# Half copies on GpSimd one run of scatters ahead, and stage blocks closed without a GpSimd drain

## The chip, the cores and the metric

The kernel runs on one core of a Trainium2 chip. Its time is the device time of one execution in microseconds (us); the numbers given are medians over runs. The engines are TensorE (PE; its weight loads are listed as PEld), VectorE (DVE), ScalarE (ACT), GpSimd (POOL) and SyncE (SP, which issues most plain transfers). A `q` behind an engine's name, as in POOLq, means its sequencer: the part that reads the instruction list, waits for semaphores and hands work to the engine.

## What is computed

The reference is one macaron block over 16 sequences of 512 tokens with 128 features: half a feed-forward layer, an attention layer, half a feed-forward layer, each behind a layer norm and added to x. The feed-forward layer has a shared expert and 8 routed ones, of which each token takes its best two.

```
x = x + 0.5 * ffn(layernorm(x))
x = x + attention(layernorm(x))
x = x + 0.5 * ffn(layernorm(x))

ffn(x): scores = x @ router                 # 8 experts, the best two of each token
        gate   = sigmoid(score)             # 0 for the experts not taken
        shared = (silu(x @ w_in_sh.T) * (x @ w_sw_sh.T)) @ w_out_sh.T
        routed = sum over e of (silu(g*x @ w_in[e]) * (g*x @ w_sw[e])) @ w_out[e]
        return shared + routed
```

## The kernel before

The program is five stages, each written as one `nc.Block()`: inside a block the five engines run lists of their own and meet through semaphores; at its end all five join before the next block begins. The join goes through GpSimd: the other engines report, GpSimd collects the reports and releases all.

**Stage 1** (line 316) normalises x in 16 blocks of 4 tiles of 128 tokens, routes each token, and runs the shared expert. For each block VectorE writes the normalised rows into the first of two payload copies, `PAY[:, b % 4, 0]` (`norm`, semaphore `normed`), writes gate and destination into both (`gate`, `gated`) and the row numbers into `POS` (`dve_place`, `placed`). GpSimd copies the first payload into the second in two halves of two tiles (line 404, semaphore `pay1`) and scatters the rows to the DRAM table `pairs` by indirect transfers, one for each tile and choice, so 8 for a block and 128 in the stage (line 411). `norm(b)` waits until the scatters of block b - 4 have landed, as there are four payload buffers.

**The experts' stages** (line 754, run twice, as stages 2 and 4) read `pairs` in 71 tiles of 256 rows, sorted by expert, and GpSimd scatters each tile's results back to DRAM with two indirect transfers (line 820).

**Stage 3** (line 922) adds the routed results to x (GpSimd: `total`, line 968, and `added`, line 973, eight blocks ahead of the scatters), runs attention, and normalises, routes and scatters for the second feed-forward layer. Here GpSimd's part of a block is `second(b, h)`, the half copies (lines 980 and 982), and `scatter(b, j)`, two indirect transfers for one tile (line 992). There are three payload buffers. After the loop VectorE builds the table of tiles for the experts.

**Stage 5** (line 1448) adds the routed results and stores the output; it has no indirect transfers.

Before it leaves its block in stages 1 to 4, GpSimd waits on the semaphores of all its scatters (lines 420, 823, 1009).

GpSimd's loop in stage 1 is:

```
for b in range(NB):
    for h in range(2):
        if h == 0: pool.wait_ge(k["normed"], b + 1)
        pool.tensor_copy(<second half h>, <first half h>).then_inc(k["pay1"], 1)
        if h == 0:
            pool.wait_ge(k["gated"], b + 1)
            pool.wait_ge(k["placed"], b + 1)
        pool.wait_ge(k["pay1"], 2 * b + h + 1)
        <4 indirect scatters of half h>
```

Of the kernel before, what the change touches and what calls it, by code (L numbers as in the profile page):

```python
# [15 lines left out]
BT = 4  # L16
TOPK = 2
# [22 lines left out]
def macaron(nc, batch, wq, bq, wk, bk, wv, bv, wo, bo, router, w_in_sh, w_out_sh, w_sw_sh,  # L40
            w_in_e, w_sw_e, w_out_e, out):
    B, S, D = batch.shape
# [3 lines left out]
    NB = T // BT  # L46
# [17 lines left out]
    RB = 4  # L64
# [9 lines left out]
    pairs = nc.dram_tensor("pairs", [E * CAP + DUMMY * 2 * P, ROW], F32).ap()  # L74
# [3 lines left out]
    with ExitStack() as ctx:  # L78
        def sb(name, shape, dt=F32, mem=ctx):
            return mem.enter_context(nc.sbuf_tensor(name, shape, dt))  # L80
# [57 lines left out]
        POS = sb("POS", [P, RB, BT, TOPK], U32)  # L138
# [15 lines left out]
        scattered1 = sems("scattered1_", RB)  # L154
# [158 lines left out]
                sp.dma_start(pairs[ds(row, 2 * P), :].rearrange("(h p) r -> p h r", p=P), pad_rows[:, 2 * e:2 * e + 2, :]).then_inc(k["padded"], 16)  # L313
            sp.wait_ge(k["padded"], 16 * E * (ffn + 1))

        with ExitStack() as mem, nc.Block() as block:
            PAY = sb("PAY1", [P, RB, TOPK, BT, ROW], mem=mem)
            XT1 = XTR[:, 0:RB * W].rearrange("p (r w) -> p r w", r=RB)
            XTH = sb("XTH1", [P, RB, W], F32R, mem=mem)
# [43 lines left out]
            @block.gpsimd  # L363
            def _(pool):
                st = Steps(pool, pool_s)
                for m, v in ((ident, 0.0), (before, 1.0), (ones, 1.0), (eps_c, EPS)):
                    ins = pool.memset(m[tuple(slice(None) for _ in m.shape)], v)
                    if m is not eps_c:
                        st.did(ins)
                ins.then_inc(k["prep_done"], 1)  # L370
                st.settle()
                st.did(pool.affine_select(out=ident[:, :], in_=ident[:, :], compare_op=ALU.not_equal, fill=1.0,
                                          base=0, pattern=[[-1, P]], channel_multiplier=1))

                st.did(pool.affine_select(out=before[:, :], in_=before[:, :], compare_op=ALU.is_gt, fill=0.0,
                                          base=0, pattern=[[1, P]], channel_multiplier=-1))
                st.did(pool.iota(ints[:, E:2 * E], pattern=[[1, E]], base=0, channel_multiplier=0))
                st.did(pool.iota(ints[:, 0:E], pattern=[[CAP, E]], base=0, channel_multiplier=0))
                st.did(pool.iota(dest[:, :, :], pattern=[[N, TOPK], [P, T]], base=0, channel_multiplier=1))
                st.settle()  # L380
                st.did(pool.tensor_copy(expert_no[:, :], ints[:, E:2 * E]))
                st.did(pool.tensor_copy(region[:, :], ints[:, 0:E]))
                st.did(pool.tensor_copy(next_row[:, :], ints[:, 0:E]))
                st.settle()
                pool.memset(pad_rows[:, :, :], 0.0).then_inc(k["prep_done"], 1)
                pool.wait_ge(k["prep_done"], 2)
                st.did(pool.iota(ints[:, :], pattern=[[P, 2 * E]], base=PADS + 2 * E * P, channel_multiplier=1))
                st.settle()
                pool.tensor_copy(pad_rows[:, :, D:D + 1].bitcast(I32), ints[:, :].unsqueeze(2)).then_inc(k["consts"], 1)
                st.did(pool.memset(upto[:, :, :], 1.0))  # L390
                st.did(pool.iota(tile_i[:, :], pattern=[[1, NTAB]], base=0, channel_multiplier=0))
                for u in range(SLOTS):
                    st.did(pool.memset(places[:, u:u + 1], float(E ** u)))
                st.settle()
                st.did(pool.affine_select(out=upto[:, :, :], in_=upto[:, :, :], compare_op=ALU.is_ge, fill=0.0,
                                          base=0, pattern=[[1, E], [-1, E]], channel_multiplier=0))
                st.did(pool.tensor_copy(tile_no[:, :], tile_i[:, :]))

                for b in range(NB):
                    for h in range(2):  # L400
                        half = slice(h * BT // 2, (h + 1) * BT // 2)
                        if h == 0:
                            pool.wait_ge(k["normed"], b + 1)
                        pool.tensor_copy(PAY[:, b % RB, 1, half, 0:D], PAY[:, b % RB, 0, half, 0:D]).then_inc(k["pay1"], 1)
                        if h == 0:
                            pool.wait_ge(k["gated"], b + 1)
                            pool.wait_ge(k["placed"], b + 1)
                        pool.wait_ge(k["pay1"], 2 * b + h + 1)
                        for j in range(h * BT // 2, (h + 1) * BT // 2):
                            for c in range(TOPK):  # L410
                                pool.indirect_dma_start(  # L411
                                    pairs, bass.IndirectOffsetOnAxis(ap=POS[:, b % RB, j, c:c + 1], axis=0),
                                    PAY[:, b % RB, c, j, :], None).then_inc(scattered1[b % RB], 16)
                    if b == 1:
                        pool.wait_ge(k["pads_written"], 16)
                        st.did(pool.iota(ints[:, :], pattern=[[P, 2 * E]], base=PADS, channel_multiplier=1))
                        st.settle()
                        pool.tensor_copy(pad_rows[:, :, D:D + 1].bitcast(I32), ints[:, :].unsqueeze(2))\
                            .then_inc(k["consts"], 1)
                for s in scattered1:  # L420
                    pool.wait_ge(s, SENT * NB // RB)
# [329 lines left out]

        def experts(ffn):
            done = NT * ffn
            with ExitStack() as mem, nc.Block() as block:
                XS = sb(f"XS{ffn}", [P, XB, 2, ROW], mem=mem)
                YO = sb(f"YO{ffn}", [P, XB, 2, D], mem=mem)
                XG = sb(f"XG{ffn}", [P, 2, 2, D], mem=mem)
# [161 lines left out]

        experts(0)  # L920

        with ExitStack() as mem, nc.Block() as block:
            PAY = sb("PAY2", [P, AB, TOPK, BT, ROW], mem=mem)
            Y2 = sb("Y2", [P, 2, TOPK, BT, D], mem=mem)
            AN = sb("AN", [P, 2, BT, D], mem=mem)
# [38 lines left out]
            @block.gpsimd  # L964
            def _(pool):
                def total(b):
                    pool.wait_ge(y_loaded[b % 2], 32 * (b // 2 + 1))
                    pool.tensor_tensor(Y2[:, b % 2, 0, :, :], Y2[:, b % 2, 0, :, :], Y2[:, b % 2, 1, :, :], ALU.add)\
                        .then_inc(k["summed"], 1)

                def added(b):
                    pool.wait_ge(k["summed"], b + 1)
                    pool.tensor_tensor(x_block(b), x_block(b), Y2[:, b % 2, 0, :, :], ALU.add)\
                        .then_inc(k["a_added"], 1)

                def second(b, h):
                    half = slice(h * BT // 2, (h + 1) * BT // 2)
                    if h == 0:
                        pool.wait_ge(k["normed"], NB + b + 1)
                        pool.tensor_copy(PAY[:, b % AB, :, :, AT_DEST:AT_DEST + 1].bitcast(I32),  # L980
                                         dest[:, :, BT * b:BT * b + BT].unsqueeze(3))
                    pool.tensor_copy(PAY[:, b % AB, 1, half, 0:D], PAY[:, b % AB, 0, half, 0:D])\
                        .then_inc(k["pay2"], 1)

                def scatter(b, j):
                    if j == 0:
                        pool.wait_ge(k["gated"], NB + b + 1)
                        pool.wait_ge(k["placed"], NB + b + 1)
                    if j % 2 == 0:
                        pool.wait_ge(k["pay2"], 2 * b + j // 2 + 1)  # L990
                    for c in range(TOPK):
                        pool.indirect_dma_start(pairs, bass.IndirectOffsetOnAxis(ap=POS[:, b % AB, j, c:c + 1], axis=0),  # L992
                                                PAY[:, b % AB, c, j, :], None).then_inc(scattered2[b % AB], 16)

                for i in range(-8, NB):
                    if 0 <= i < NB:
                        second(i, 0)
                        scatter(i, 0)
                    if 0 <= i + 8 < NB:
                        total(i + 8)  # L1000
                    if 0 <= i < NB:
                        scatter(i, 1)
                        second(i, 1)
                        scatter(i, 2)
                    if 0 <= i + 8 < NB:
                        added(i + 8)
                    if 0 <= i < NB:
                        scatter(i, 3)
                for n in range(AB):
                    pool.wait_ge(scattered2[n], SENT * len(range(n, NB, AB)))  # L1010

# [433 lines left out]

        experts(1)

        with ExitStack() as mem, nc.Block() as block:
            YF = sb("YF", [P, YBUFS, TOPK, BT, D], mem=mem)
            KH = sb("KHf", [P, 2, W], F32R, mem=mem)  # L1450
            KL = sb("KLf", [P, 2, W], F32R, mem=mem)
# [72 lines left out]
```

## Time and profile before

| what | value |
|---|---|
| median of 3 runs | 991.87 us (988.06 to 992.55) |
| the profiled execution's own time | 988.04 us |
| its span, first to last instruction | 986.3 us |
| granted TensorE clock, mean | 0.926 of full speed |
| PE, DVE, ACT, POOL busy | 84%, 65%, 58%, 65% of the span |

The span is what the rows below are measured on; 1.74 us of the profiled execution lie around it. Busy time leaves out instructions that a sequencer handles alone, such as waits, branches and drains; they have rows of their own when a line is asked for. "Idle before" an instruction is the time its engine did nothing ahead of it, put down to what ended that idleness.

### The profile page before, as it was taken

Reading aid. Unit: us, or ns where it says so; the run is one execution under the profiler, and the core shown is the slowest. Engines: PE = TensorE matmul, PEld = TensorE weight load, DVE = VectorE, ACT = ScalarE, POOL = GpSimd, SP = SyncE. Lnnn points to the kernel's source line nnn. Section 1 sums busy time; section 2 is a strip of 40 time slices with the busy share of each in tenths; the row PEclk is TensorE's granted clock in tenths of the full one; section 3 lists DMA queues with packets and bytes.
Section 4 is the critical chain, followed back from the end, with each engine's and each line's share of the span. In section 5 each row is a group of like instructions: output and inputs, shape, how many; then the busy total and the mean of one; then the engine's idle time right before and its main releaser. Section 6 shows DMA issues by size and latency. Waiting matters only on the chain. (4 is left out here: it accounts for less than half of the span.)

```text
span 986.3 us, 19495 instructions
## 1 busy us (share of the span) xinstructions
PE 833.1 (84%) x5857; PEld 729.1 (74%) x5857; DVE 644.4 (65%) x2022; ACT 573.3 (58%) x1662; POOL 645.0 (65%) x701
## 2 busy tenths in 40 slices
PE   4787777619999999379999999996499999994997
PEld 3676666509999999336776767775499999993886
DVE  6796655506666666157899998886366666661665
ACT  3324232117777777279988888862277777772332
POOL 4777777736777777470688887677367777774331
PEclk9997777859999999779999999998699999997999
DMA  9511111322333333250112211112333333333653
GB/s 242 182 47 45 46 44 46 85 70 71 102 108 107 109 101 103 72 158 15 50 63 74 76 40 39 36 44 71 80 85 106 102 108 102 106 98 109 171 153 105
DMA packets 112921, 88.01 MB, mean 89 GB/s; under 512 B 13427, under 2 KB 102133, under 8 KB 112821
## 3 DMA queue, kind: packets, MB, share of 16 engines
q1 hardware_dynamic: 94816, 51.08, 20.2%
q0 software_dynamic: 17280, 35.69, 10.7%
q8 instruction: 51, 0.84, 0.4%
q14 instruction: 50, 0.40, 0.2%
q10 hardware_dynamic: 724, 0.01, 0.0%
HBM read 43.68 MB, written 43.04 MB: 88 GB/s over the span
## 5 line engine op out<-in xcount | busy, mean ns | idle before, releaser
L820 POOL DMA_INDIRECT results<-YO,XS x284 | 275.6, 970 | 120.0 <-issue 84.7
L802 DVE TENSOR_TENSOR HT<-bank,SG 128x512 f32<-128x512 f32 x142 | 98.2, 691 | 131.6 <-PE bank L888 131.6
L886 PE MATMUL bank<-XSH,WX 128*128 128x256 f32 x568 | 174.0, 306 | 0.3 <-DVE WX L811 0.3
L992 POOL DMA_INDIRECT pairs<-PAY,POS x128 | 134.5, 1051 | 58.9 <-issue 28.7
L411 POOL DMA_INDIRECT pairs<-PAY,POS x128 | 126.2, 986 | 57.8 <-issue 30.8
L887 PE MATMUL bank<-XSL,WX 128*128 128x256 f32 x568 | 162.2, 285 | 0.0
L888 PE MATMUL bank<-XSH,WX 128*128 128x256 f32 x568 | 161.8, 285 | 0.0
L904 PE MATMUL bank<-WOE,HT 128*128 x1136 | 150.3, 275 | 0.1
L904 PEld LDWEIGHTS bank<-WOE,HT 128*128 128x128 f32 x1136 | 138.1, 192 | 0.5 <-issue 0.5
L844 ACT ACTIVATE XG<-XS 128x128 f32<-128x128 f32 x284 | 111.0, 393 | 43.5 <-DMA XS<-pairs 43.4
L863 ACT ACTIVATE SG<-bank 128x512 f32<-128x512 f32 x142 | 84.9, 598 | 48.5 <-PE bank L888 48.4
L886 PEld LDWEIGHTS bank<-XSH,WX 128*128 128x128 f32 x568 | 110.0, 194 | 1.1 <-issue 1.1
L887 PEld LDWEIGHTS bank<-XSL,WX 128*128 128x128 f32 x568 | 110.6, 195 | 0.0
L888 PEld LDWEIGHTS bank<-XSH,WX 128*128 128x128 f32 x568 | 110.2, 194 | 0.0
L811 DVE CAST WX<-WE 128x1024 fp32r x142 | 97.9, 690 | 0.0
L1215 ACT ACTIVATE PR<-bank,NM 128x128 f32<-128x128 f32 x256 | 90.6, 379 | 1.1 <-DVE NM L1035 1.0
L894 PE MATMUL bank<-ident,XG 128*128 128x128 f32 x284 | 55.6, 278 | 34.2 <-ACT XG L844 34.2
L456 ACT ACTIVATE SSG<-bank 128x512 f32<-128x512 f32 x32 | 19.1, 595 | 111.4 <-PE bank L636 111.4
L808 DVE TENSOR_TENSOR XSL<-bank,XSH 128x256 fp32r<-128x256 f32 x142 | 58.9, 415 | 34.7 <-ACT XSH L849 34.4
L855 ACT ACTIVATE YO<-bank 128x256 f32<-128x256 f32 x142 | 54.7, 385 | 35.8 <-PE bank L904 35.7
L1339 PE MATMUL bank<-KT,QT 128*128 128x512 f32 x128 | 66.2, 600 | 1.9 <-ACT PR L1215 1.9
L1363 PEld LDWEIGHTS bank<-V,PT 128*128 128x128 f32 x512 | 62.0, 192 | 6.7 <-issue 6.7
(197 smaller groups left out, 1756.0 us busy)
## 6 DMA issues: line engine op xcount, KB each, us to landing
XS<-pairs SPq DMA_DIRECT2D x142, 130.0 KB, 2.3
Y<-results SPq DMA_DIRECT2D x32, 256.0 KB, 3.2
YF<-results SPq DMA_DIRECT2D x32, 256.0 KB, 3.4
results<-YO,XS POOLq DMA_INDIRECT x284
pairs<-PAY,POS POOLq DMA_INDIRECT x256, 2.3
out<-X SPq DMA_DIRECT2D x16, 256.0 KB, 2.5
pairs<-pad_rows SPq DMA_DIRECT2D x16, 130.0 KB, 4.0
pairs<-pad_rows SPq DMA_DIRECT2D x1, 1040.0 KB, 13.7
```

Of the source, the lines that this page charges most:

```text
L411: pool.indirect_dma_start(pairs, bass.IndirectOffsetOnAxis(ap=POS[:, b % RB, j, c:c + 1], axis=0), PAY[:, b % RB, c, j, :], None).then_inc ...
L802: dve.tensor_tensor(HT[:, i % 2, :], bank[4 + i % 2][:, :], SG[:, i % 2, :], ALU.mult)\
L811: dve.tensor_copy(WX[:, i % 2, :, :].rearrange("p h f -> p (h f)"), WE[:, ds(e * 4 * F, 4 * F)]).then_inc(k["e_weights"], 1)
L820: pool.indirect_dma_start(results, bass.IndirectOffsetOnAxis(ap=XS[:, u, j, AT_DEST:AT_DEST + 1].bitcast(U32), axis=0), YO[:, u, j, :], No ...
L844: act.activation(XG[:, i % 2, j, :], XS[:, slot(i), j, 0:D], ACT.Copy, scale=XS[:, slot(i), j, AT_GATE:AT_GATE + 1]).then_inc(k["xs_scaled ...
L863: act.activation(SG[:, i % 2, :], bank[2 + i % 2][:, :], ACT.Silu).then_inc(k["e_silu"], 1)
L886: pe.matmul(ps, WX[:, i % 2, 1, w], hi, start=True, stop=False)
L887: pe.matmul(ps, WX[:, i % 2, 0, w], lo, start=False, stop=False)
L888: mm = pe.matmul(ps, WX[:, i % 2, 0, w], hi, start=False, stop=True)
L904: mm = pe.matmul(chunk(bank[6 + i % 2], j), HT[:, i % 2, (2 * c + j) * P:(2 * c + j + 1) * P], WOE[:, ds(e * FC * D + c * D, D)], start=(c ...
L992: pool.indirect_dma_start(pairs, bass.IndirectOffsetOnAxis(ap=POS[:, b % AB, j, c:c + 1], axis=0), PAY[:, b % AB, c, j, :], None).then_inc ...
L1215: ins = act.activation(PR[:, b % 2, a, g * P:(g + 1) * P], chunk(bank[4 + a % 2], g), ACT.Exp, bias=NM[:, b % 2, a, g:g + 1], accum_out=SU ...
```

## The change

In stage 1 the half copies get a function of their own, `second`, and the loop issues each of them one run of four scatters earlier: both halves of block 0 ahead of the first scatter, then the first half of block b + 1 between the two runs of block b. In stage 3 the second half copy moves from between the second and third tile's scatters to behind the first tile's. The four blocks of stages 1 to 4 are opened with `no_gpsimd_drain=True`: GpSimd's part of the join at the end of each is then semaphores alone. The last block keeps its form.

```
-        with ExitStack() as mem, nc.Block() as block:
+        with ExitStack() as mem, nc.Block(no_gpsimd_drain=True) as block:
...
+                def second(b, h):
+                    half = slice(h * BT // 2, (h + 1) * BT // 2)
+                    if h == 0:
+                        pool.wait_ge(k["normed"], b + 1)
+                    pool.tensor_copy(PAY[:, b % RB, 1, half, 0:D], PAY[:, b % RB, 0, half, 0:D]).then_inc(k["pay1"], 1)
+
+                def scatter(b, h):
+                    if h == 0:
+                        pool.wait_ge(k["gated"], b + 1)
+                        pool.wait_ge(k["placed"], b + 1)
+                    pool.wait_ge(k["pay1"], 2 * b + h + 1)
+                    for j in range(h * BT // 2, (h + 1) * BT // 2):
+                        for c in range(TOPK):
+                            pool.indirect_dma_start(
+                                pairs, bass.IndirectOffsetOnAxis(ap=POS[:, b % RB, j, c:c + 1], axis=0),
+                                PAY[:, b % RB, c, j, :], None).then_inc(scattered1[b % RB], 16)
+
+                second(0, 0)
                 for b in range(NB):
...
+                    second(b, 1)
+                    scatter(b, 0)
+                    if b + 1 < NB:
+                        second(b + 1, 0)
+                    scatter(b, 1)
...
         def experts(ffn):
             done = NT * ffn
-            with ExitStack() as mem, nc.Block() as block:
+            with ExitStack() as mem, nc.Block(no_gpsimd_drain=True) as block:
...
                 for i in range(-8, NB):
                     if 0 <= i < NB:
-                        second(i, 0)
                         scatter(i, 0)
+                        second(i, 1)
                     if 0 <= i + 8 < NB:
                         total(i + 8)
                     if 0 <= i < NB:
                         scatter(i, 1)
-                        second(i, 1)
                         scatter(i, 2)
                     if 0 <= i + 8 < NB:
                         added(i + 8)
                     if 0 <= i < NB:
                         scatter(i, 3)
+                    if 0 <= i + 1 < NB:
+                        second(i + 1, 0)
```

## Rows read from the trace of the kernel before

**Rows 1.** Waits of POOL, then of DVE: us in total, times, longest.
```profile
POOL pairs L411 <- issue: 30.8, 96, 1.8
POOL pairs L411 <- POOL PAY L404: 16.5, 31, 0.8
POOL pairs L992 <- DVE POS L239: 16.1, 4, 9.6
...
DVE PAY L511 <- DMA pairs<-PAY,POS: 28.9, 8, 5.8
```

**Rows 2.** Timeline of POOL in stage 1: start us, us; idle before in brackets.
```profile
19.22 1.15 POOL L411 DMA_INDIRECT pairs<-PAY,POS  x1 [10.43 <-DVE POS L239]
...
64.98 0.41 POOL L404 COPY PAY<-PAY 128x256 f32<-128x256 f32 x1
66.20 1.08 POOL L411 DMA_INDIRECT pairs<-PAY,POS  x1 [0.81 <-POOL PAY L404]
...
71.78 0.98 POOL L411 DMA_INDIRECT pairs<-PAY,POS  x1 [0.28 <-POOL PAY L404]
...
209.10 0.97 POOL L411 DMA_INDIRECT pairs<-PAY,POS  x1 [0.30 <-issue]
```

**Rows 3.** Busy time in stage 1 of line 411, then of line 404.
```profile
19.00:210.10 191.10, 126.22 (x128) 0.84 0.26 73
...
19.00:210.10 191.10, 16.84 (x31) 0.84 0.26 73
```

**Rows 4.** Sequencers at the blocks' ends, by the block's line: ns, first and last start.
```profile
L316 DVEq DRAIN  x1: 730/730/730, 194.1 to 194.1; - x1
L316 POOLq DRAIN  x1: 2682/2682/2682, 211.7 to 211.7; - x1
L316 SPq EVENT_SEMAPHORE  x1: 17/17/17, 214.5 to 214.5; - x1
...
L754 ACTq DRAIN  x2: 413/413/413, 402.8 to 893.1; - x2
L754 POOLq DRAIN  x2: 3467/3472/3477, 409.4 to 899.7; - x2
...
L922 DVEq DRAIN  x1: 725/725/725, 699.3 to 699.3; - x1
L922 POOLq DRAIN  x1: 2002/2002/2002, 701.7 to 701.7; - x1
...
L1513 POOLq DRAIN  x1: 196/196/196, 0.4 to 0.4; - x1
```

**Rows 5.** POOLq's waits, lines 408 (from 60 to 84 us) and 421: ns, starts.
```profile
L408 POOLq EVENT_SEMAPHORE  x2: 43/43/43, 65.4 to 77.0; - x2
...
L421 POOLq EVENT_SEMAPHORE  x2: 17/30/43, 205.0 to 211.4; - x2
```

**Rows 6.** Timeline of POOL in stage 3: a scatter with no wait behind `total`.
```profile
537.90 1.27 POOL L968 TENSOR_TENSOR Y<-Y 128x512 f32<-128x512 f32 x1
539.34 1.04 POOL L992 DMA_INDIRECT pairs<-PAY,POS  x1 [0.17 <-issue]
```

**Rows 7.** Line 404 alone: ns min/median/max, first and last start.
```profile
L404 POOL COPY PAY<-PAY x32: 393/412/969, 8.4 to 204.6; 128x256 f32<-128x256 f32 x32
```

**Rows 8.** Timelines of POOL and of DVE over the same block of stage 1.
```profile
124.70 0.41 POOL L404 COPY PAY<-PAY 128x256 f32<-128x256 f32 x1
...
130.71 0.89 POOL L404 COPY PAY<-PAY 128x256 f32<-128x256 f32 x1
...
126.13 1.12 DVE L511 TENSOR_SCALAR PAY<-X,MV,RST 128x128 f32<-128x128 f32 x4 [0.49 <-DMA pairs<-PAY,POS]
...
130.67 0.68 DVE L527 TENSOR_TENSOR XTL<-XTR,XTH 128x512 fp32r<-128x512 f32 x1
```

**Rows 9.** Timeline of DVE: when block 2's row numbers are ready.
```profile
39.41 0.22 DVE L239 TENSOR_REDUCE POS<-PICK 128x8 uint32<-128x64 f32 x1
```

**Rows 10.** Timeline of POOL: its first instruction of stage 3.
```profile
417.24 1.26 POOL L968 TENSOR_TENSOR Y<-Y 128x512 f32<-128x512 f32 x1 [9.43 <-DMA Y<-results]
```

More of the change, by code:

```diff
@@ L397, in _ @@
                 st.did(pool.tensor_copy(tile_no[:, :], tile_i[:, :]))
-                for b in range(NB):
[L400 to L413, printed above, removed]
+                def second(b, h):
[14 more added lines that the diff above has]
+                second(0, 0)
+                for b in range(NB):
+                    second(b, 1)
[3 more added lines that the diff above has]
+                    scatter(b, 1)
                     if b == 1:
@@ L920, in macaron @@
         experts(0)
-        with ExitStack() as mem, nc.Block() as block:
+        with ExitStack() as mem, nc.Block(no_gpsimd_drain=True) as block:
             PAY = sb("PAY2", [P, AB, TOPK, BT, ROW], mem=mem)
@@ L1446, in macaron @@
         experts(1)
-        with ExitStack() as mem, nc.Block() as block:
+        with ExitStack() as mem, nc.Block(no_gpsimd_drain=True) as block:
             YF = sb("YF", [P, YBUFS, TOPK, BT, D], mem=mem)
```

## The prediction, made before the result

> **What bounds the kernel now.** I read the waits of each engine first, then the timelines at the places they name, then what the sequencers do at the ends of the blocks. In stage 1 GpSimd sets the pace. The waits of POOL [rows 1] say that its scatters stood idle 96 times on "issue" (0.32 us each, its own hand-over from one indirect transfer to the next) and 31 times on its own copy of line 404, and only once on another engine, ahead of the first scatter. VectorE, the other way, waits 28.9 us for scatters to land. So from the first scatter at 19.22 to the end of the last at 209.10 + 0.97 [rows 2] GpSimd's list is the chain: 190.85 us, made of 126.2 us of scatters and 16.84 us of 31 copies [rows 3], 30.8 + 16.5 us of the two idle kinds, and 0.5 us of other things. Around a copy the reader should see two different gaps [rows 2]: 0.81 us where a block begins and 0.28 us in its middle.
>
> The second thing to see is the join. In stages 1 to 4 the last sequencer to arrive is GpSimd's, and it then spends 2.68, 3.47, 2.00 and 3.48 us in a DRAIN [rows 4]. The other engines have long drained: VectorE at 194.8 in stage 1, ScalarE at 403.2 and 893.5, VectorE at 700.0 in stage 3. SyncE is released at 214.5, right behind GpSimd's drain (211.7 + 2.68). Nobody works meanwhile, so these 11.6 us are all on the path.
>
> **The change part by part.** *Copies in stage 1.* The number of copies and scatters stays; what changes is that the semaphore a run of scatters waits for was raised a run earlier. Two things make up the gaps before. At a block's start an extra sequencer wait runs exactly when the copy ends (65.4, while the copy of 64.98 ends at 65.39), and the scatter follows 0.8 us behind it [rows 2, 5]; in the middle the scatter itself waits and follows by 0.28. After the change neither has to wait for the copy just ahead of it. Does the sequencer then prepare the scatter during the copy? It can run ahead: line 421, which stands behind the stage's last four scatters in the list, was handled at 205.0, four scatters before the last began at 209.10 [rows 2, 5]. A scatter that follows a GpSimd operation with no wait between them starts 0.17 us after it [rows 6]. Nearest in the other direction is the ordinary gap between scatters, about 0.30. I take 0.17 for all 30 remaining gaps, since that row is the same sequence of an arithmetic instruction and a scatter, and keep 0.30 as the bound.
>
> *The copies' own length.* Alone a copy takes 0.41 us, but the mean of the 31 is 0.54 and the longest 0.97 [rows 3, 7]. The long ones are in mid-block, where a copy meets line 527 of VectorE: 130.71 against 130.67 [rows 8]. VectorE's list there starts from the landing of a scatter (line 511, at 126.13, 1.43 us behind the scatter's end at 124.70), so the two keep step. With the gap cut by 0.64 the mid-block copy would start about 130.07 and end at 130.48, just ahead of line 527. I take 0.45 us for a copy: about a third of the lengthening stays. The bounds are 0.41 and 0.54.
>
> [...]
>
> *Sum of stage 1.* One copy, the second half of block 0, moves ahead of the first scatter, where GpSimd idles anyway (10.43 us), and its gap becomes an ordinary one. After: 126.2 + 31.1 (97 ordinary gaps) + 30 x 0.45 + 30 x 0.17 + 0.5 = 176.4, so 14.5 us less. Bounds: 175.2 (15.6 less) with 0.41 us copies, and 183.1 (7.8 less) with 0.54 us copies and gaps of 0.30.
>
> *What is late next in stage 1.* The new first-half copy waits for `normed` of the next block with four scatters queued behind it, so it must be early. At 126.13 VectorE normalises block 12 (it waited for block 8's scatters), while GpSimd is at block 9 [rows 2, 8]: three blocks ahead. Tightest is block 2's row numbers, ready at 39.63 [rows 9]; a new scatter of block 2 would begin about 41.2, and a scatter begins about 0.9 us after its row numbers, so 0.6 us are left. VectorE ends the stage 16 us before GpSimd and most of its blocks move forward with the scatters.
>
> *Stage 3.* `second(i + 1, 0)` at the end of an iteration is the same place in GpSimd's list as `second(i, 0)` at the start of the next, so the 0.81 us gap stays. Only the second half moves, and there a 0.28 us gap becomes 0.17, about 0.1 us a block. In the middle GpSimd has slack (it waited four times on VectorE, 16.1 us [rows 1]), so I count the last four blocks: 0.4 us. Bounds: 0, and 1.7, after which VectorE's arrival at 700.0 decides [rows 4].
>
> *The drains.* Removed: 2.68 + 3.47 + 2.00 + 3.48 = 11.6 us. What stays are sequencer waits of 0.02 to 0.05 us [rows 4, 5], so 11.5. Lower bound: the drain at the program's start, with only short fills ahead of it, took 0.196 us; if that much stays at each of four joins, 10.8. What a drain does inside isn't in the trace. If it is GpSimd work that must be done anyway, it moves to GpSimd's next instruction: in stage 3 that begins 4.1 us after the release and waits for a transfer [rows 10], which covers 3.47 us; elsewhere the cover is longer.
>
> [...]
>
> *Total.* 14.5 + 0.4 + 11.5 = 26.4 us less. Against the profiled execution's own 988.04 (span 986.3 and 1.74 around it) that gives 961.6. The median of the runs shown is 3.8 us above that execution, with runs from 988.06 to 992.55, so the same sum from the median gives 965.5. I take 964.
>
> **The rivals.**
>
> *The hand-over isn't hidden.* The scatter's preparation starts only when the copy ends, whatever it waits for; 0.81 and 0.28 stay. For it: the extra wait at 65.4 costs 0.5 us beyond the mid-block gap although it needs 0.043 itself. Against: the 0.17 us row and the sequencer's lead. Then stage 1 saves only the copy that moved (0.4), and the time is 964 + 14.1 = 978.
>
> *The drains' time returns.* The drain finishes something that the next block's first transfers need, and SyncE's first load is late instead. For it: the lengths differ from stage to stage, as of something real. Against: GpSimd has by then waited for all its scatters, and the loads go through SyncE's queue. Time: 964 + 11.5 = 975.5.
>
> *Neither gives anything:* both at once, 990, no change.
>
> *Slower.* The moved first-half copy blocks GpSimd's queue: if `normed` of the next block came late, four scatters would stand behind it, 15 times. The saving is used up at 26.4 / 15 = 1.8 us a block, and from 2.1 us on the kernel is slower by over 0.5%; at 2.5 it takes 1001. Against: VectorE is three blocks ahead. This would need VectorE to lose some 30 us.
>
> **How the numbers follow.** Both parts work: 0.72. Hand-over not hidden: 0.13. Drains return: 0.08. Neither: 0.04. Slower: 0.03. The likeliest case's own range is from 988.04 - 15.6 - 1.7 - 11.6 = 959 to 992.55 - 7.8 - 10.8 = 974; with 2 us below for the scatter of runs, and above as far as the two middle rivals (975.5 and 978), the range is 957 to 979. Some 0.5%, or 5 us, is what a measurement of this kernel tells from no change. Faster by more: 0.72 + 0.13 + 0.08 = 0.93; within it 0.04; slower 0.03.
>
> **What would show it.** In stage 1: copies followed by a scatter after about 0.17 us at both places (0.8 would be the first rival), most copies at 0.41, first to last scatter about 176 us, and no wait of POOL on VectorE but the first. At the joins: no POOLq DRAIN on the lines of the four blocks, and SyncE released within 0.3 us of GpSimd's arrival; if its first load or GpSimd's first instruction then starts as late as before, the second rival is right. The experts' stages should keep their length. Wrong would make it: a VectorE stage 1 that can't follow the faster scatters, shown by waits of POOL on POS or PAY.

## The result, and the profile after

The changed kernel takes 968.56 us (median of 10 runs, 963.0 to 974.62), the kernel before beside it 990.21. The ratio is 0.9769, 95% interval 0.9732 to 0.9806: about 22.9 us less (21.7 between the two medians). The forecast was 964, with a range from 957 to 979 and 0.93 on faster. The profiled execution of the changed kernel took 972.9 us, one of its longer ones.

A correction first. The section on the change says that the last block keeps its form. The diff gives `no_gpsimd_drain=True` to stage 5's block too. Its drain took 1.41 us at 970.8 in the kernel before, while SyncE, whose report was the last, came at 985.9, so it lay beside the path.

Stage 1, timeline of POOL in the changed kernel (line 403 is the half copy, line 412 the scatter):

```profile
19.11 1.15 POOL L412 DMA_INDIRECT pairs<-PAY,POS  x1 [10.09 <-DVE POS L239]
...
24.14 0.41 POOL L403 COPY PAY<-PAY 128x256 f32<-128x256 f32 x1
24.71 0.98 POOL L412 DMA_INDIRECT pairs<-PAY,POS  x1 [0.16 <-POOL PAY L403]
...
29.49 0.40 POOL L403 COPY PAY<-PAY 128x256 f32<-128x256 f32 x1
30.06 1.11 POOL L412 DMA_INDIRECT pairs<-PAY,POS  x1 [0.17 <-issue]
...
197.50 0.96 POOL L412 DMA_INDIRECT pairs<-PAY,POS  x1 [0.30 <-issue]
```

Both gaps behind a copy, 0.81 and 0.28 us in [rows 2], are now 0.16 to 0.17 (29 of the 30; one is 0.22). First to last scatter is 179.35 us (before 190.85, forecast 176.4). Busy windows of line 412, then of line 403, over the same stretch:

```profile
19.00:198.50 179.50, 131.76 (x128) 0.84 0.28 79
...
19.00:198.50 179.50, 12.63 (x30) 0.84 0.28 79
```

Against [rows 3] the copies are short (0.42 us on average), but the same 128 scatters take 5.5 us more. Mostly this happens where VectorE is running an instruction whose two inputs both stand in SBUF, the memory in which the program also keeps the payload of the scatters. Two subtractions matter here: line 536 makes XTL, what is left of the transposed x when its rounded copy XTH is taken off, and line 589 does the same for the experts' weights, four times. POOL, then DVE:

```profile
113.58 0.41 POOL L403 COPY PAY<-PAY 128x256 f32<-128x256 f32 x1
114.15 1.44 POOL L412 DMA_INDIRECT pairs<-PAY,POS  x1 [0.16 <-POOL PAY L403]
115.90 0.97 POOL L412 DMA_INDIRECT pairs<-PAY,POS  x1 [0.30 <-issue]
117.17 1.54 POOL L412 DMA_INDIRECT pairs<-PAY,POS  x1 [0.30 <-issue]
...
114.05 0.68 DVE L536 TENSOR_TENSOR XTL<-XTR,XTH 128x512 fp32r<-128x512 f32 x1
...
116.68 1.20 DVE L589 TENSOR_TENSOR WE<-stage,WE 128x1024 fp32r<-128x1024 f32 x1
```

Of the stage's 17 scatters over 1.1 us, 13 begin while one of these two subtractions runs and take 1.18 to 1.66 us; a 14th that begins during one takes 0.97. The scatters that begin ahead of the subtraction for XTL and are still running when it starts keep their 0.96 to 0.98.

The joins, sequencers by the block's line, to be held against [rows 4]:

```profile
L316 SPq EVENT_SEMAPHORE  x2: 17/17/17, 180.6 to 200.2; - x2
L316 ACTq EVENT_SEMAPHORE  x2: 17/17/17, 182.6 to 200.2; - x2
L316 PEldq EVENT_SEMAPHORE  x2: 51/51/51, 186.7 to 200.2; - x2
L316 DVEq EVENT_SEMAPHORE  x2: 21/21/21, 187.4 to 200.2; - x2
L316 POOLq EVENT_SEMAPHORE  x2: 17/17/17, 200.1 to 200.2; - x2
...
L316 POOLq COMPARE_BRANCH  x1: 38/38/38, 199.9 to 199.9; - x1
...
L763 POOLq EVENT_SEMAPHORE  x4: 17/17/17, 402.9 to 887.8; - x4
L763 POOLq COMPARE_BRANCH  x2: 33/33/33, 402.7 to 887.5; - x2
...
L931 DVEq EVENT_SEMAPHORE  x2: 21/21/21, 691.9 to 692.0; - x2
L931 POOLq EVENT_SEMAPHORE  x2: 17/17/17, 691.9 to 692.0; - x2
...
L931 POOLq COMPARE_BRANCH  x1: 33/33/33, 689.7 to 689.7; - x1
L931 DVEq DRAIN  x1: 725/725/725, 691.1 to 691.1; - x1
```

The rows also show the order in the join. In stage 1 SyncE, ScalarE, TensorE (PEld) and VectorE have their first semaphore event at 180.6 to 187.4 us, GpSimd has its first at 200.1, behind its arrival (the branch) at 199.9, and the second event of all five starts at 200.2. In the kernel before, on the same line, GpSimd's two events start at 214.4 and 214.5, behind its drain, and those of the four others at 214.5. In stage 3 of the changed kernel GpSimd arrives at 689.7 and has its first event at 691.9, when VectorE has its first.

GpSimd has no drain, and releases 0.3 us after its arrival in stages 1, 2 and 4. In stage 3 VectorE's drain, from 691.1, is now the last, and holds the release until 692.0.

The release rows give the stages' lengths, from one release to the next, in the profiled executions (us; the reduction is explained with the experiments):

| kernel | 1 | 2 | 3 | 4 | 5 |
|---|---|---|---|---|---|
| before | 214.5 | 198.6 | 290.8 | 199.5 | 82.9 |
| changed | 200.2 | 202.8 | 289.0 | 195.8 | 83.3 |
| before, reduction | 214.4 | 199.1 | 291.5 | 199.4 | 83.5 |
| order alone, reduction | 203.0 | 199.0 | 291.0 | 199.4 | 82.9 |
| drains alone, reduction | 212.2 | 196.9 | 288.6 | 196.5 | 83.3 |
| changed, reduction | 200.5 | 196.7 | 287.4 | 195.4 | 82.6 |
| changed, both cures | 195.3 | 196.8 | 288.0 | 196.7 | 83.0 |

One entry of the changed kernel is off: stage 2 lost a drain of 3.5 us and yet is 4.2 us longer. There GpSimd's scatters set the pace, and some are long. Timeline of POOL, then of DVE, in the changed kernel's stage 2:

```profile
344.63 0.98 POOL L829 DMA_INDIRECT results<-YO,XS  x1 [0.30 <-issue]
345.91 1.24 POOL L829 DMA_INDIRECT results<-YO,XS  x1 [0.30 <-issue]
...
346.35 0.68 DVE L820 CAST WX<-WE 128x1024 fp32r x1
```

The scatter here during which VectorE's cast of an expert's weights starts takes 1.24 us, the one ahead of it 0.98. Over the whole stage, 25 of the 142 scatters take more than 1.05 us, and all 25 lie beside a cast; of the 49 that meet no cast none is over 0.98. Not each that meets a cast is longer: of the 60 during which a cast starts, 44 take 0.96 to 0.97 us and 16 take 1.01 to 1.31. In the profile of the kernel before, stage 2 has 2 scatters over 1.05 us.

### The profile page after: what moved, and what is told of

It reads as the page before. It is cut to its first block and busy times, and to the rows that moved or that the text cites. A ratio compares the mean times of both kernels' runs of the same rounds, so it can differ in the third digit from the quotient of the medians.

```text
span 971.2 us, 19510 instructions
## 1 busy us (share of the span) xinstructions
PE 835.8 (86%) x5857; PEld 730.8 (75%) x5857; DVE 652.0 (67%) x2022; ACT 567.5 (58%) x1662; POOL 650.8 (67%) x701
## 5 line engine op out<-in xcount | busy, mean ns | idle before, releaser
L829 POOL DMA_INDIRECT results<-YO,XS x284 | 282.5, 995 | 117.8 <-issue 80.8
L1001 POOL DMA_INDIRECT pairs<-PAY,POS x128 | 134.9, 1054 | 59.7 <-issue 32.5
L412 POOL DMA_INDIRECT pairs<-PAY,POS x128 | 131.8, 1029 | 44.7 <-issue 31.9
L820 DVE CAST WX<-WE 128x1024 fp32r x142 | 99.9, 704 | 0.2
L1373 PEld LDWEIGHTS bank<-V,PT 128*128 128x128 f32 x512 | 64.3, 198 | 6.7 <-issue 6.7
L1373 PE MATMUL bank<-V,PT 128*128 128x128 f32 x512 | 68.5, 283 | 0.0
```

Source lines behind the costliest of these rows:

```text
L820: dve.tensor_copy(WX[:, i % 2, :, :].rearrange("p h f -> p (h f)"), WE[:, ds(e * 4 * F, 4 * F)]).then_inc(k["e_weights"], 1)
L829: pool.indirect_dma_start(results, bass.IndirectOffsetOnAxis(ap=XS[:, u, j, AT_DEST:AT_DEST + 1].bitcast(U32), axis=0), YO[:, u, j, :], No ...
L1373: mm = pe.matmul(chunk(bank[2], a), PT[:, a % 2, g * P:(g + 1) * P], V[:, b % 2, g, :], start=False, stop=(a == BT - 1 and g == G - 1))
```

## The experiments

My theory was that each part brings its share by itself, that the shortfall in stage 1 is contention between scatters and VectorE's two-input instruction, and that the 4.2 us of stage 2 are no consequence of the join but the same kind of contention. Rivals: the drains' time returns later; the parts work only together.

### One part at a time

**Stage 1's order alone.** `second` and `scatter` as in the changed kernel's stage 1; everything else as before.

> The kernel before with stage 1's new order of copies alone; the joins keep their drains and stage 3 its order. My theory, from the trace of the changed kernel (stage 1's first to last scatter 179.4 us in place of 190.9): the gaps behind the copies go from 0.28 and 0.81 us to 0.17, copies stay near 0.41, some scatters are lengthened instead; stage 1 is 11 to 12 us shorter and nothing is given back later: ratio 0.988 (0.985 to 0.990). Rival, order and joins are worth their sum only together (the order moves the end of stage 1, but the drain there grows by what was won): ratio 0.995 or above. Rival, the prediction's full size: 14.5 us, ratio 0.985, with the change's smaller total due to the drains.

977.12 us, ratio 0.9871 (0.9834 to 0.9907), stage 1 at 204.0 us. As the theory had it; stages 2 to 5 keep the lengths of before within 0.1 us.

**The drains alone.**

```
-        with ExitStack() as mem, nc.Block() as block:
+        with ExitStack() as mem, nc.Block(no_gpsimd_drain=True) as block:
```
(at all four places, stage 5's among them)

> The kernel before with GpSimd's drain taken out at the joins alone; both orders of copies are those of before. My theory: the four drains of 2.68, 3.47, 2.00 and 3.48 us were on the path and stand for nothing that must be done later, except that in stage 3 VectorE's own drain (725 ns, begun 2.4 us before GpSimd's in the kernel before) may then end last: 11 to 11.5 us less, ratio 0.9885 (0.986 to 0.991). Rival, their time returns in the next stage's first transfers or in the experts' stages: ratio 0.997 or above, with stage 2 some 4 to 8 us longer than before apart from its drain, as the one profile of the changed kernel has it (7.7 us).

984.77 us, ratio 0.9944 (0.9911 to 0.9977): 5.5 us, half of what was expected, and the interval excludes 11.3. Stage 2 took 202.0 us in the profile, with 22 scatters over 1.05 us, all beside a cast. Stage 5, which has no scatters, took 85.1 us for 82.9, at a granted clock of 0.92 for 0.93; no run shows why. Taken alone this speaks for the rival, that the time returns.

**Stage 3's order alone.** `second(i, 1)` behind `scatter(i, 0)`, `second(i + 1, 0)` at the end of the iteration.

> The kernel before with stage 3's moved half copies alone. My theory: nothing to 1.7 us, since the gap ahead of a block's first scatter stays and the middle of stage 3 has slack on GpSimd: ratio 0.998 to 1.000. Rival, the moved copy meets VectorE's two-input instructions elsewhere in the block and is lengthened or lengthens scatters: ratio 1.002 or above. Rival, stage 3 gained the 1.8 us that the profile of the changed kernel has, all of it through the order: ratio 0.998.

990.91 us, ratio 0.9995 (0.9959 to 1.0031): nothing that can be measured, as forecast (0.4 us, bounds 0 and 1.7).

### What lengthens a scatter in stage 1

**XTL from PSUM.** PSUM holds the program's `bank` tiles, which TensorE's matmuls write (`MATMUL bank<-` in the rows below). One SBUF input is left in VectorE's subtraction:

```
-  dve.tensor_tensor(XTL[..], XT1[:, b % RB, :], XTH[..], ALU.subtract)
+  dve.tensor_tensor(XTL[..], bank[0][:, :], XTH[..], ALU.subtract)
...
-  pe.wait_ge(k["xt_high"], b)     # turn(b)
+  pe.wait_ge(k["xt_split"], b)
```

> The changed kernel, but in stage 1 VectorE's subtraction that makes XTL reads x from the PSUM bank and no longer from its SBUF copy XTR, so that one SBUF input is left in place of two; TensorE waits for that subtraction before it writes the bank again. Theory: scatters that run beside this two-input subtraction are the ones that last 1.44 to 1.48 us in place of 0.97; with one SBUF input they return to about 0.97, once or twice a block, and stage 1 is 3 to 6 us shorter than the changed kernel's 179.4 from first to last scatter: ratio 0.971 to 0.974 against the kernel before, where the changed kernel has 0.977. Rival: the lengthening comes with any VectorE instruction of that length and the scatters stay as long: ratio 0.977. Rival on the other side: the later release of the bank holds up TensorE and VectorE: ratio 0.98 or above.

985.66 us, ratio 0.9964 (0.9929 to 1.0): the theory's mechanism and the rival's price. Groups by line over stage 1:

```profile
L412 POOL DMA_INDIRECT pairs<-PAY,POS x128 | 125.4, 979 | 60.5 <-issue 46.3 <-DVE POS L239 11.8 <-POOL PAY L403 2.5
...
L196 PE MATMUL bank<-ident,PAY 128*128 128x128 f32 x64 | 15.1, 378 | 62.8 <-DVE XTL L536 54.2 <-DVE PAY L520 8.6
```

The scatters fell from 131.8 to 125.4 us, but TensorE waited 54.2 us for XTL before it could write its bank again, and GpSimd's own idle time grew with it: stage 1 took 213.0 us. Timeline of POOL, then of DVE, in this kernel: a scatter that begins 0.03 us into the subtraction is no longer lengthened.

```profile
123.90 0.96 POOL L412 DMA_INDIRECT pairs<-PAY,POS  x1 [0.30 <-issue]
...
123.87 0.68 DVE L536 TENSOR_TENSOR XTL<-bank,XTH 128x512 fp32r<-128x512 f32 x1
```

**The same, with the subtraction early in VectorE's list.** `low(i + 1)` moves ahead of `dve_top(i + 1)`.

> The changed kernel, but stage 1's subtraction for XTL reads PSUM in place of its second SBUF input, as tried before, and now stands ahead of the routing work of its block in VectorE's list, where XTH is already there, so that TensorE gets its bank back early. Theory: the scatters stay near 0.98 us (125.4 us for 128, where the changed kernel has 131.8) and TensorE no longer waits 54 us for XTL, so stage 1 is 4 to 7 us shorter than the changed kernel's 200.2: ratio 0.970 to 0.973. Rival: TensorE still gets the bank late or VectorE's routing is pushed back, GpSimd waits for row numbers: ratio 0.978 or above.

966.35 us (959.38 to 974.33), ratio 0.9718 (0.9672 to 0.9764), beside 968.56 and 0.9769 for the changed kernel in another session: the intervals overlap, so the gain is read from the trace. Stage 1 took 196.1 us, 4.1 less than in the changed kernel, with this row:

```profile
L412 POOL DMA_INDIRECT pairs<-PAY,POS x128 | 126.9, 992 | 45.4 <-issue 32.1 <-DVE POS L239 10.8 <-POOL PAY L403 2.5
```

Idle time is as in the changed kernel (44.7), and the scatters are 4.9 us shorter. It is the input and not the place in the list: with XTL from PSUM, the 8 scatters (here 10) that begin while this subtraction runs take 0.96 to 0.99 us, where in the changed kernel 9 of 10 took 1.18 to 1.48. So most of the lengthening came with the second SBUF input: 4.9 us of the 5.5 went with it. The subtraction of line 589, which the trace shows beside the 1.54 us scatter, kept its two, and three scatters beside it still take 1.30 to 1.48 us.

### What lengthens stages 2 and 4

The cast is replaced by a reduction that moves the same numbers; it takes 1.21 us on average, the cast 0.70 (rows below; no run shows what makes it longer):

```
-  dve.tensor_copy(WX[..], WE[:, ds(e * 4 * F, 4 * F)])
+  dve.tensor_reduce(WX[..], WE[:, ds(e * 4 * F, 4 * F)].bitcast(F32).unsqueeze(2), AXX, ALU.add)
```

It was timed on the kernel before, on the drains alone, on stage 1's order alone, and on the changed kernel.

> The kernel before, but in the experts' stages VectorE's copy of an expert's weights (the cast WX<-WE, 0.68 us) is written as a reduction over an innermost dimension of one element, which moves the same numbers one at a time, so about 1.1 to 1.2 us. Theory: stages 2 and 4 have no fixed length (198.6 and 199.5 us in the profile of before, 198.6 and 199.6 with the reordered stage 1, but 207.8 and 204.7 in the profile with the reordered stage 3, whose code up to there is that of before), because some scatters meet the 0.68 us cast and last 1.0 to 1.24 us in place of 0.97; without such a cast all last 0.97, both stages stay near 198.6 and 199.5, the runs lie within some 5 us (29 runs of before: 987.0 to 1002.4), median about 987, ratio 0.996. Rival, the lengthening has another cause: spread as before, ratio 1.000. Rival, the longer VectorE instruction sets the pace of a tile (2.55 us now): ratio 1.005 or above.

> The kernel before with GpSimd's drains taken out at the joins, and the same reduction in place of the cast. Theory: the drains' removal alone measured 5.5 us because it happened to come with more lengthened scatters in stages 2 and 4 (202.0 us in its profile's stage 2, against 198.6 - 3.5 = 195.1 expected); with the cast gone the joins are worth their full 11.3 us beside the kernel before with the same reduction: median about 976, ratio 0.985. Rival, half of the drains' time is really given back: median about 981, ratio 0.991, and then a stage after a join is longer by it.

> The changed kernel with the same reduction in place of the cast. Theory: stage 2 at about 195 us in place of 202.8, stage 4 near 196; the runs lie close together, median about 964, ratio 0.973 (0.971 to 0.976), and the difference to the kernel before with the same reduction is 11.5 us of stage 1 and 11.3 us of joins, 22.8 in all. Rival, the reduction sets the pace: slower than the changed kernel's 968.6.

> The kernel before with stage 1's order of copies alone and the reduction in place of the cast, which with the two kernels already timed makes a table of four without the lengthened scatters in stages 2 and 4: neither part 990.5, drains out 977.8, both 964.5. Theory: the two parts add up, so this one lies near 990.5 - 13.3 = 977.2 (976 to 979), ratio 0.9865, the order's share being stage 1's 190.9 to 179.4 us. Rival: the order is worth its sum only without the drains: 980 or above, ratio 0.99.

| with the reduction | median us | lowest to highest, runs | with the cast |
|---|---|---|---|
| before | 990.51 | 989.14 to 992.11, 12 | 990.61 (987.27 to 998.31) |
| order alone | 977.80 | 976.13 to 981.49, 6 | 977.12 (975.21 to 980.58) |
| drains alone | 977.79 | 975.65 to 979.25, 6 | 984.77 (978.31 to 992.75) |
| changed | 964.45 | 963.88 to 966.11, 6 | 968.56 (963.0 to 974.62) |

In the last column the kernel before is of the session of three of the four timings with the reduction; the others are of earlier sessions. The ratios to the unmodified kernel before are 0.9991 (0.9969 to 1.0014), 0.9831 (0.9789 to 0.9873; the kernel before had a median of 996.5 in that session), 0.9853 (0.9816 to 0.989) and 0.9726 (0.969 to 0.9762).

Groups by line, the changed kernel and then the same with the reduction:

```profile
L829 POOL DMA_INDIRECT results<-YO,XS x284 | 282.5, 995 | 117.8 <-issue 80.8 <-ACT YO L864 36.2 <-DMA results<-YO,XS 0.9
...
L820 DVE CAST WX<-WE 128x1024 fp32r x142 | 99.9, 704 | 0.2
```

```profile
L831 POOL DMA_INDIRECT results<-YO,XS x284 | 273.1, 962 | 119.3 <-ACT YO L866 69.3 <-issue 49.1 <-DMA results<-YO,XS 0.9
...
L821 DVE TENSOR_REDUCE WX<-WE 128x1024 fp32r x142 | 171.5, 1208 | 0.1
```

VectorE's instruction is 0.5 us longer, the scatters are 9.4 us shorter in sum, and stage 2 goes from 202.8 to 196.7. In none of the profiles with the reduction does a scatter of stages 2 and 4 take more than 1.05 us. The runs of before lie within 3 us in place of 11. The expectation for the kernel before, 987, was missed by 3.5: the reduction gives back there what it wins. In the two profiles the scatters fall by 2.3 us in sum (275.6 to 273.3), but the idle time ahead of them grows by 2.7 (120.0 to 122.7), as part of the pace passes to the chain that fills YO: GpSimd's waits on ScalarE's YO rise from 34.3 to 73.0 us there, and from 36.2 to 69.3 in the rows above.

The drains alone now bring 990.51 - 977.79 = 12.7 us, the order alone 12.7, both 26.1: the parts add up within a microsecond, and no drain's time returns. The order's figure is the weakest, as it crosses two sessions in which the unmodified kernel before had 990.6 and 996.5; its profile has stage 1 shorter by 11.4 us. Half of the drains' share had been hidden under longer scatters: 984.77 - 977.79 = 7.0 us. In the two profiles stage 2 differs by 5.0 us (202.0 and 196.9) and its scatters by 6.1 in sum (143.5 and 137.4). Why that kernel's runs met the cast more often than those of before (whose median moved by 0.1) isn't shown; an offset between the two engines' rhythms, set anew at each start of stage 2, would do it, but no run tried that.

### What makes the two gaps

**The waits ahead of the copy.** The kernel before, with the waits for `gated` and `placed` moved ahead of the first half copy; no copy is issued earlier.

> The kernel before, but in stage 1 the waits for gate and row numbers stand ahead of the first half copy; no copy is issued earlier. Theory, the 0.81 us at a block's start are an extra sequencer wait that runs behind the copy: with it out of the way the gap is that of the block's middle, 0.28 us, so 15 x 0.53 = 8 us less, minus what longer scatters take (they took 5.6 us in the changed kernel): ratio 0.992 to 0.997. Rival, only a copy issued a run of scatters ahead shortens the gaps: 0.81 us stay, ratio 1.000. Rival, the gap goes to 0.17 as well: 0.991.

985.21 us, ratio 0.9886 (0.9837 to 0.9934). Timeline of POOL, at the two places (line 406 the copy, 410 the scatter):

```profile
63.92 0.42 POOL L406 COPY PAY<-PAY 128x256 f32<-128x256 f32 x1
64.61 0.98 POOL L410 DMA_INDIRECT pairs<-PAY,POS  x1 [0.28 <-POOL PAY L406]
...
69.53 0.41 POOL L406 COPY PAY<-PAY 128x256 f32<-128x256 f32 x1
70.22 0.98 POOL L410 DMA_INDIRECT pairs<-PAY,POS  x1 [0.28 <-POOL PAY L406]
```

0.81 has become 0.28 with no copy moved, and stage 1 is 205.3 us long, 9.2 shorter. The waits that ran behind the copy are therefore most of the order's gain; to issue the copies ahead brings the last 0.11 us a gap (stage 1 at 204.0 us with the whole order). Not all of the 9.2 is the gaps, which are 15 x 0.53 = 8.0: the copies are 3.6 us shorter in sum (16.84 to 13.25) and the scatters 3.7 longer (126.22 to 129.96), and the one idle time of 1.85 us on "issue" [rows 1] is gone. It stands in every profile with the old order and in none with the whole new order but that of XTL from PSUM; no run shows its cause. The ratio stands for 11 us, 2 more than stage 1's 9.2, and more than was expected; the interval (6.6 to 16.2 us) holds both.

### What a drain waits for

**Drains put back later.** The changed kernel with `pool.drain()` behind the first data wait of stages 2 to 5.

> The changed kernel with a drain of GpSimd put back into each of stages 2 to 5, but behind the stage's first wait for data, some 13 us after the join in stages 2 and 4 and some 4 us after it in stages 3 and 5. One look at how long these drains last. If a drain finishes work that only a drain starts, they last as long as at the joins (2.68, 3.47, 2.00, 3.48 us). If it waits for something that ends by itself in the background, they are near the 0.2 us of the drain at the program's start. No measurable change of the time by the drains in stages 2 and 4 if they are short.

One execution, 990.29 us. The lengths, by the drain's line (829 in stages 2 and 4, 980 in stage 3, 1489 in stage 5):

```profile
L829 POOLq DRAIN  x2: 2002/2342/2682, 211.9 to 713.5; - x2
...
L980 POOLq DRAIN  x1: 3477/3477/3477, 411.8 to 411.8; - x1
...
L1489 POOLq DRAIN  x1: 3467/3467/3467, 908.8 to 908.8; - x1
```

These are the lengths of [rows 4] to the nanosecond, though the drains now begin 4 to 15 us after GpSimd's arrival at the join. Here a drain's length belongs to the stage whose work lies ahead of it, and 4 to 15 us of delay don't shorten it: it isn't waiting for something that ends by itself in that time. What it does in this time no run shows. Stage 5's drain, with no scatters ahead of it, has no fixed length: 1.41 to 1.94 us in the six profiles that have it. The time itself can't be charged to the drains: stages 2 and 4 took 208.5 and 204.3 us, with scatters of 1.03 us on average.

### A version that beats both

**Both cures on the changed kernel:** XTL from PSUM and early, and the reduction.

> The changed kernel with both cures: the subtraction for XTL from PSUM and early in VectorE's list (stage 1 at 196.1 us, 4.1 less than the changed kernel), and the reduction in place of the cast in stages 2 and 4 (196.7 and 195.3 us). Theory: both add up, 964.5 - 4.3 = about 960 us, runs within some 4 us, ratio 0.969. Rival: the reduction's own cost in stage 2 grows or stage 1's gain is lost at the join: 964 or above.

961.55 us (959.52 to 962.51), ratio 0.966 (0.9621 to 0.9699): 1.6 above the expected 960 and the fastest median of all, with runs within 3 us. Stage 1 is 195.3 us long (table above).

## Why the prediction was right, step by step

**The gaps.** Right: 0.17 forecast, 0.16 to 0.17 measured at both places. The reason was right too, and the waits-first run divides it: of 0.81 us, 0.53 were the waits behind the copy, and 0.11 the scatter's wait for a copy just ended. The first rival (gaps stay) is out.

**The copies.** 0.45 us forecast, 0.42 measured. As argued, the mid-block copy now ends just ahead of the subtraction and isn't stretched (113.99 against 114.05). A copy that begins first and is still running when the subtraction starts, for which the prediction had no row, stands in the run of stage 1's order alone: it begins 0.20 us ahead of the subtraction (46.81 against 47.01) and keeps 0.42 us, and the subtraction takes 0.77 in place of 0.68.

**The sum of stage 1** is the term that was mis-sized: 14.5 us forecast, 11.5 measured, inside the bounds (7.8 to 15.6). The scatters were taken over at their old 126.2 us. Against the sum, the idle time came out at 34.6 us for 36.2 (the 0.32 us for an ordinary gap had the single 1.85 us in it; the others are 0.30) and the copies 0.9 lower, but the scatters 5.5 higher. With the copies out of its way the subtraction meets a scatter. The prediction asked what a copy would meet after the change, and didn't ask it of the scatters. What the scatters met is measured: 9 of the 10 scatters that begin during the subtraction for XTL take 1.18 to 1.48 us, and 4.9 us came back when one SBUF input went.

**The drains.** Forecast 11.5. The reduction's kernels show 12.7 in the medians, and 214.4 - 212.2 + 199.1 - 196.9 + 291.5 - 288.6 + 199.4 - 196.5 + 83.5 - 83.3 = 10.4 in single profiles; the two lie on either side of the forecast, within what such runs scatter (3 to 4 us). The second rival (the time returns) is out, although the first measurement of the drains alone pointed to it. Its argument, that a drain's length is "something real", was half right: the lengths stay the same wherever the drain stands, but with the reduction no stage after a join is longer without it (table). In stage 3 VectorE's arrival can decide now, as the prediction noted; in the changed kernel's profile it did.

**Stage 3's order.** 0.4 us forecast, nothing measurable.

**"The experts' stages should keep their length"** was wrong in a way that no term held: stages 2 and 4 have no fixed length. Where scatters are lengthened beside the cast, a stage is longer (stage 2 of the changed kernel by 6.1 us, 202.8 against 196.7 with the reduction), and how often that happens differs from profile to profile. With the reduction the change is worth 990.51 - 964.45 = 26.1 us, beside the forecast sum of 26.4. Part of that closeness is luck: by stage, the two profiles with the reduction differ by 13.9, 2.4, 4.1, 4.0 and 0.9 us, where the forecast comes to 17.2, 3.5, 2.4, 3.5 and 0. Stage 1 fell short by 3, and stages 3 and 5 made up 2.6 that no term of the sum held and no run explains. With the cast the change is worth 22.9. Of the 4.6 us between forecast and median (968.56 against 964), the reduction takes back 4.1.

**Slower through `normed`.** Out: POOL waited in stage 1 for VectorE's row numbers only once, ahead of the first scatter, and for `normed` not at all after that; once it waited 0.2 us for the gate.

## What to carry to other kernels

In an engine's list, try the waits that are long fulfilled ahead of the short work, not between it and what follows: on GpSimd here that alone made stage 1 shorter by 9 us, of the order's gain of about 11. When a change removes an overlap between two engines of which one stretches the other (a copy of 0.41 us took 0.89 beside line 527 [rows 8]), ask which instruction will be beside the other one next, and price that too. And when one part measured alone gives half its share with a wide spread, look for a stage whose length varies by itself and take that variation away before believing that the time "returns".

## What the runs showed of the hardware

- Stage 1: an indirect scatter of 0.97 us took 1.18 to 1.66 us in 13 of the 14 cases in which it began during one of VectorE's subtractions with two SBUF inputs (changed kernel), and 0.96 to 0.99 in all 18 in which it began during the subtraction for XTL when one input of that came from PSUM (8 and 10 in the first two kernels with XTL from PSUM).
- Stage 2 of the changed kernel: of the 60 scatters during which the cast of 128x1024 (0.70 us on average over stages 2 and 4) began, 44 took 0.96 to 0.97 us and 16 took 1.01 to 1.31. With the same data moved by a reduction (1.21 us on average), the 284 scatters of stages 2 and 4 took 0.962 us on average.
- GpSimd's drains had the same length in every profile behind the same work: 2.68 us behind stage 1's scatters, 3.47 to 3.48 behind an experts' stage, 2.00 behind stage 3, whether they ran at once (the kernel before and five others) or 4 to 15 us later (drains put back later).
- From a copy to an indirect scatter on GpSimd it took 0.81 us with a further wait between them and 0.28 where the scatter waited for that copy (kernel before), and 0.16 to 0.17 in 29 of 30 cases where what it waited for was done earlier (changed kernel).
